# Where two large fill transfers are issued: at the front, or inside the attention stage

## The chip, the cores and the metric

The kernel runs on one core of a Trainium2 chip. The core has five engines, each with its own queue of instructions: TensorE (PE, matrix products; PEld are its weight loads), VectorE (DVE), ScalarE (ACT), GpSimd (POOL), and SyncE (SP), which computes nothing and issues transfers. Sixteen DMA engines carry out the transfers. The metric is the device time of one execution in microseconds (us). Before the change it is 2920.88 us, the median of three runs between 2917.49 and 2922.86.

## The reference

The input is x, 8 batches of 512 by 375 numbers. Five steps follow one another, on 3000 tokens (8 x 375) of width 256:

```
h = tok(x)                                    # DCT over 512, first 64 coefficients, times W, plus b, times alpha
h = h + attention(layernorm(h))               # 16 heads of 64, rope, causal softmax
h = h + experts0(layernorm(h))                # 16 experts of 128, 4 chosen per token, and a shared one
h = h + delta_scan_attention(layernorm(h))    # 16 heads of 16, a decaying sum over the tokens
h = h + experts1(layernorm(h))                # 8 experts of 1024, 2 chosen per token, and a shared one
```

All of it is in float32.

## The kernel before

The kernel keeps the hidden state, the normed state and its transpose in the on-chip memory throughout. Each engine has one program, and the stages are set apart by barriers numbered 1 to 8: `barrier(eng, k)` (line 304) drains the engine, adds one to a common semaphore and waits until all five engines have done so. So no engine goes on before the last of the five arrives, SP among them.

Stage 1 is the DCT step with the first layer norm, batch by batch. Stage 2, between barriers 1 and 2, is the first attention. It walks over units of one batch and one pair of heads (8 pairs in each of 8 batches); `walk_units` (line 356) writes batch 0 out, runs batches 1 to 6 in a loop over the batch with an inner loop over the middle pairs, and writes batch 7 out. In one step TensorE projects a unit (`project`, line 585), turns queries and keys (595), makes scores for the next unit (604), turns (613) and applies (622) the probabilities of another, and projects out (642); VectorE adds biases (1300, 1304, 1310), masks (1325) and divides (1331, 1334); GpSimd copies the batch's normed columns (`place_tile`, line 1110, at the start of each batch) and finishes rope (1116, 1117). No step of this stage issues or awaits a transfer once its weights are there.

For the weights, TensorE (line 579) and VectorE (1293) wait on the semaphore `load_attn` for five loads, and GpSimd (1100) on `load_rows` for six. GpSimd then clears two buffers (1102, 1103), which VectorE waits for, and copies the first batch's columns, which TensorE waits for.

The experts are fed through two row buffers in the chip's main memory: `xs0_dram` (109 slots of 128 rows) for the first, `xs_dram` (31 slots of 256 rows) for the second. A row is 257 numbers. Slots are not filled to the last row, so both buffers are first filled with one empty row, by a broadcast of `empty_row` to all rows: 14006.5 KB and 7967.0 KB. GpSimd waits for `slots0_empty` before it scatters the first experts' rows, behind barrier 3, and for `slots_empty` before it scatters the second experts' rows, behind barrier 6.

SP's program sets the order of the transfers. It issues the loads of stage 1 (lines 393 to 406), the eleven loads for attention and the rows (410 to 420), the two broadcasts (422, 423), and then takes part in barriers 1 and 2; behind barrier 2 come the loads for the routing (427 on).

Of the kernel before, what the change touches and what calls it, by code (L numbers as in the profile page):

```python
# [86 lines left out]
def build(nc, x, dct, tok_w, tok_b, tok_alpha, w_in, b_in, w_out, b_out, sincos, mask, ident_in,  # L87
# [3 lines left out]
    with ctx:  # L91
# [3 lines left out]
        def sem(name):  # L95
            return ctx.enter_context(nc.semaphore(name))
# [190 lines left out]
        def s(name):  # L287
            if name not in S:
                S[name] = sem(name)
            return S[name]  # L290
# [13 lines left out]
        def barrier(eng, k):  # L304

            eng.drain().then_inc(phase_done, 1)  # L306
            eng.wait_ge(phase_done, 5 * k)
# [81 lines left out]
        def _(sp):  # L389
# [29 lines left out]
            sp.dma_start(g1w[:, :, :], gate1_w).then_inc(s("load_rows"), 16)  # L419
            sp.dma_start(dest[:, :, :], dest_in).then_inc(s("load_rows"), 16)  # L420

            sp.dma_start(xs0_dram, empty_row.partition_broadcast(SLOTS0 * SR0)).then_inc(s("slots0_empty"), 16)
            sp.dma_start(xs_dram, empty_row.partition_broadcast(SLOTS * SR)).then_inc(s("slots_empty"), 16)
            barrier(sp, 1)
            barrier(sp, 2)

            sp.dma_start(R0.earlier, earlier).then_inc(s("load_route0"), 16)
# [1316 lines left out]
```

## Time and profile before

| what | us |
|---|---|
| median of three runs | 2920.88 |
| lowest and highest run | 2917.49, 2922.86 |
| profiled execution, first to last instruction (its span; the page gives no other time of it) | 2925.8 |
| TensorE busy in it | 2214.4 (76%) |
| VectorE busy | 1178.0 (40%) |
| ScalarE busy | 688.3 (24%) |
| GpSimd busy | 637.5 (22%) |

The profile shows one execution. A row of a timeline has the start, the duration, the engine, the line of the kernel, the operation, what it writes and reads, and how many instructions the row joins; square brackets hold the idle time of the engine just before, and what ended it. "issue" as the releaser means that the engine waited for nothing that the profile shows. A row of the waits has the engine and line that waited, the engine and line waited for, the total in us, the number of times and the longest. A trailing q, as in SPq, means the engine's instruction queue. The page cuts the span into 40 equal slices and writes the busy share of each in tenths. "PEclk" is the granted clock of TensorE as a share of its upper level, 2.4 GHz; 0.50 is the lower level, 1.2 GHz.

### The profile page before, as it was taken

To read this page: it belongs to the slowest core of one execution; us is meant where nothing else is said; L and a number is where in the kernel's file an instruction comes from. 1 tells how busy PE (TensorE), PEld (TensorE's weight loads), DVE (VectorE), ACT (ScalarE), POOL (GpSimd) and SP (SyncE) were. 2 spreads that over 40 slices of the span, in tenths; PEclk is the share of its full clock that TensorE was granted. 3 is DMA by queue.
4 is the path that set the end of the run, shared out by engine and by line. 5 is a ranking of instruction groups with operands and counts; after the bars stand their busy time and mean duration, and the time that the engine had idled before them with its cause. 6 is when DMAs were issued, how large, how long until landed. Compare 5 with 4: busy or idle time off the path is not lost.

```text
span 2925.8 us, 38476 instructions
## 1 busy us (share of the span) xinstructions
PE 2214.4 (76%) x10689; PEld 1729.8 (59%) x10690; DVE 1178.0 (40%) x3544; ACT 688.3 (24%) x1707; POOL 637.5 (22%) x849
## 2 busy tenths in 40 slices
PE   7000798999999998430788256789999999999970
PEld 6000576777777776420566134546668888888860
DVE  4000575777777776710344247841111111111112
ACT  1000233334334433100233134311111212112110
POOL 0000221222222221176444234316000101010100
PEclk9555899999999999575899677889999999999995
DMA  4745551000000000042344211113014444444413
GB/s 155 73 58 59 59 60 26 1 0 0 0 0 0 0 1 11 18 151 75 109 126 120 79 57 51 63 43 88 0 54 180 170 179 168 171 173 164 172 63 118
DMA packets 112896, 226.60 MB, mean 77 GB/s; under 512 B 22133, under 2 KB 92801, under 8 KB 104371
## 3 DMA queue, kind: packets, MB, share of 16 engines
q1 hardware_dynamic: 86176, 188.60, 24.0%
q0 software_dynamic: 26640, 37.13, 4.1%
q8 instruction: 27, 0.44, 0.1%
q14 instruction: 53, 0.43, 0.0%
HBM read 185.51 MB, written 66.49 MB: 86 GB/s over the span
## 4 chain that ended last, share of the span: by engine, by line
PE 39%; POOL 5%; DMA 5%; DVE 3%; issue 3%; SPq 2%; POOLq 1%; ACT 1%; PEldq 0%; PEld 0%; DVEq 0%; ACTq 0%
PE bank L889 15%; PE bank L899 7%; PE bank L681 5%; DMA arena<-expert_results 4%; PE bank L772 4%; POOL expert_rows L1149 3%; PE bank L694 3%; PE bank L787 1%; POOLq L306 1%; SPq L519 1%; ACT arena L1028 1%; PE bank L764 1%; SPq L460 1%; POOL arena L1181 1%; PE bank L554 1%
## 5 line engine op out<-in xcount | busy, mean ns | idle before, releaser
L585 PE MATMUL bank<-arena 128*125 128x384 f32 (+1 forms) x768 | 289.6, 501 | 238.3 <-POOL arena L1110 235.1
L889 PE MATMUL bank<-arena 128*128 128x256 f32 x1984 | 435.2, 380 | 0.8 <-issue 0.8
L889 PEld LDWEIGHTS bank<-arena 128*128 128x128 f32 x1984 | 375.7, 191 | 51.3 <-issue 1.2
L1653 DVE TENSOR_TENSOR arena<-bank,arena 128x256 f32<-128x256 f32 x248 | 105.4, 425 | 550.8 <-ACT arena L1061 550.8
L585 PEld LDWEIGHTS bank<-arena 128*125 128x125 f32 x768 | 132.0, 191 | 293.6 <-issue 241.7
L959 ACT ACTIVATE arena<-bank 125x125 f32<-125x125 f32 (+2 forms) x384 | 145.4, 379 | 478.8 <-PE bank L613 478.3
L622 PEld LDWEIGHTS bank<-arena 125*125 125x125 f32 x1536 | 223.4, 189 | 51.5 <-DVE normed L1334 8.5
L604 PE MATMUL bank<-arena 128*125 128x125 f32 (+2 forms) x768 | 228.4, 379 | 2.0 <-DVE arena L1318 1.6
L1116 POOL TENSOR_TENSOR arena<-arena 125x128 f32<-125x128 f32 x192 | 89.0, 463 | 630.3 <-DVE arena L1310 630.3
L899 PE MATMUL bank<-arena 128*128 128x256 f32 x992 | 219.2, 379 | 1.0 <-issue 1.0
L622 PE MATMUL bank<-arena 125*125 125x65 f32 (+1 forms) x1536 | 212.5, 261 | 6.5 <-DVE normed L1334 6.5
L899 PEld LDWEIGHTS bank<-arena 128*128 128x128 f32 x992 | 188.4, 190 | 26.9 <-issue 1.4
L1300 DVE TENSOR_TENSOR arena<-bank,normed 125x128 f32<-125x128 f32 (+1 forms) x192 | 56.0, 292 | 365.5 <-PE bank L585 364.0
L681 PE MATMUL bank<-normed_T,arena 128*128 (+1 forms) x432 | 188.1, 597 | 19.0 <-DVEq L306 17.3
L953 ACT ACTIVATE arena<-arena 125x125 f32<-125x125 f32 (+2 forms) x384 | 190.8, 497 | 14.7 <-DVE arena L1325 13.2
L1215 POOL DMA_INDIRECT expert_results<-arena,place x62 | 60.5, 976 | 597.3 <-ACT arena L1067 587.8
L1149 POOL DMA_INDIRECT expert_rows<-normed,row_of_choice x144 | 171.5, 1191 | 54.3 <-issue 52.1
L1325 DVE CUSTOM_DVE_ANT_0 arena<-bank,arena 125x125 f32<-125x125 f32 (+2 forms) x384 | 158.4, 413 | 34.1 <-issue 29.8
L1061 ACT ACTIVATE arena<-bank 128x256 f32<-128x256 f32 x248 | 95.0, 383 | 325.6 <-PE bank L889 325.6
L764 PE MATMUL bank<-ident,arena 128*128 128x128 f32 x218 | 44.1, 285 | 149.7 <-DMA arena<-expert_rows 131.8
L613 PE MATMUL bank<-ident,arena 125*125 125x125 f32 x768 | 152.0, 279 | 6.7 <-issue 5.4
L803 PE MATMUL bank<-normed_T,arena 128*128 128x375 f32 (+1 forms) x256 | 112.1, 594 | 59.4 <-ACT normed_T L932 34.3
(156 smaller groups left out, 3173.2 us busy)
## 6 DMA issues: line engine op xcount, KB each, us to landing
arena<-ffn_w_dram SPq DMA_DIRECT2D x31, 2048.0 KB, 7.8
arena<-ffn_w_dram SPq DMA_DIRECT2D x31, 1024.0 KB, 4.9
expert_rows<-empty_row_dram SPq DMA_DIRECT2D x1, 14006.5 KB, 252.8
arena<-expert_rows SPq DMA_DIRECT2D x109, 128.5 KB, 2.1
arena<-expert_results SPq DMA_DIRECT2D x32, 375.0 KB
expert_rows<-empty_row_dram SPq DMA_DIRECT2D x1, 7967.0 KB, 386.3
arena<-expert_rows SPq DMA_DIRECT2D x31, 257.0 KB, 3.2
arena<-ffn_w_dram SPq DMA_DIRECT2D x1, 6144.0 KB, 23.5
```

The costliest lines, as they stand in the source:

```text
L585: m = pe.matmul(bank[(w.par + t) % 2][0:P, 0:UW], xtb[:, c, t * P:(t + 1) * P], win[:, c, bass.ds(w.hp * UW, UW)], start=(c == 0), stop=(c ...
L604: pe.matmul(bank[4 + g % 2][0:P, 0:(qt + 1) * P], qT[:, w.par, h, qt * P:(qt + 1) * P], kT[:, w.par, 0:(qt + 1) * P], start=True, stop=Tru ...
L613: m = pe.transpose(bank[6][0:P, j * P:(j + 1) * P], pr[:, w.par, h, o:o + P], ident[0:P, 0:P])
L622: m = pe.matmul(bank[7][0:P, g * (HD + 1):(g + 1) * (HD + 1)], ptT[:, g % 2, j * P:(j + 1) * P], vv[:, bass.ds(w.hp, 1), j, h, :].rearrang ...
L681: m = pe.matmul(bank[bk + r][:, 0:GN], w(i, c, f), XT[:, c, bass.ds((2 * gg + j) * GN, GN)], start=(c == 0), stop=(c == DC - 1))
L772: m = pe.matmul(bank[2 + i % 2][0:SR0, 0:2 * F0].rearrange("p (w n) -> p w n", w=2), rowsT0[:, i % 2, c, :], w0[:, bass.ds(up_expert, 1), ...
L889: m = pe.matmul(bank[f % 2][:, q * SR:(q + 1) * SR], w(i, c, f), xsT[:, i, c, :], start=(c == 0), stop=(c == DC - 1))
L899: m = pe.matmul(bank[4 + 2 * i + a_][:, 0:D], shid[:, i, f, a_ * 128:(a_ + 1) * 128], w1_2(i, f), start=(f == 0), stop=(f == FC1 - 1))
L953: act.activation(pr[:, w.par, h, o:o + wd], sm[:, g % 2, 0:wd], ACT.Exp, bias=nmax[:, g % 2:g % 2 + 1], scale=-1.0).then_inc(s("exped"), 1)
L959: act.activation(ptT[:, g % 2, 0:wd], bank[6][0:P, 0:wd], ACT.Copy).then_inc(s("ptT_ready"), 1)
L1149: pool.indirect_dma_start(out=rows_dram, out_offset=bass.IndirectOffsetOnAxis(ap=places[:, k, t:t + 1], axis=0), in_=XN[:, t, :], in_offse ...
L1325: v.tensor_tensor_reduce(sm[:, g % 2, 0:wd], bank[4 + g % 2][0:P, 0:wd], mk[:, 3 * P - wd:3 * P], -SCALE, BIG, ALU.add, ALU.min, nmax[:, g ...
```

## The change

The two broadcasts leave the place in front of barrier 1. SP passes barrier 1, waits until the five attention loads and the six row loads have landed, and only then issues the broadcasts, in front of barrier 2.

```
             sp.dma_start(dest[:, :, :], dest_in).then_inc(s("load_rows"), 16)
 
+            barrier(sp, 1)
+
+            sp.wait_ge(s("load_attn"), 80)
+            sp.wait_ge(s("load_rows"), 96)
             sp.dma_start(xs0_dram, empty_row.partition_broadcast(SLOTS0 * SR0)).then_inc(s("slots0_empty"), 16)
             sp.dma_start(xs_dram, empty_row.partition_broadcast(SLOTS * SR)).then_inc(s("slots_empty"), 16)
-            barrier(sp, 1)
             barrier(sp, 2)
```

Nothing else is changed: the same transfers, the same sizes, the same consumers.

## Rows read from the trace of the kernel before

**Rows 1.** The page's forty slices of the span: TensorE and the DMA engines
```profile
PE   7000798999999998430788256789999999999970
DMA  4745551000000000042344211113014444444413
```

**Rows 2.** Waits between engines, whole span
```profile
POOL arena L1102 <- SPq L306: 301.7, 1, 301.7
PE bank L585 <- POOL arena L1110: 235.1, 1, 235.1
```

**Rows 3.** Timeline of SP's queue up to the routing loads
```profile
55.99 14.73 SPq L415 DMA_DIRECT2D bout_rows<-b_out_dram  x1
...
81.33 0.33 SPq L420 DMA_DIRECT2D dest<-dest_in_dram  x1
81.70 2.45 SPq L422 DMA_DIRECT2D expert_rows<-empty_row_dram  x1
84.19 217.85 SPq L423 DMA_DIRECT2D expert_rows<-empty_row_dram  x1
1160.96 0.28 SPq L427 DMA_DIRECT2D arena<-earlier_dram  x1
```

**Rows 4.** Timeline: the start of attention, and GpSimd's first scatter into a row buffer
```profile
302.52 1.35 POOL L1102 MEMSET arena<- 128x1500 f32 x1 [301.70 <-SPq L306]
...
304.53 2.25 PE L585 MATMUL bank<-arena 128*125 128x384 f32 x3 [235.10 <-POOL arena L1110]
...
1238.98 1.37 POOL L1149 DMA_INDIRECT expert_rows<-normed,row_of_choice  x1 [0.32 <-POOL normed L1146]
```

**Rows 5.** Line 306, SP's drains: ns min/median/max, first and last start
```profile
L306 SPq DRAIN  x8: 7/7/376, 302.1 to 2842.0; - x8
```

**Rows 6.** DMA issues of the page: KB, us from issue to landing
```profile
expert_rows<-empty_row_dram SPq DMA_DIRECT2D x1, 14006.5 KB, 252.8
expert_rows<-empty_row_dram SPq DMA_DIRECT2D x1, 7967.0 KB, 386.3
```

**Rows 7.** Windows of the front: last three columns PEclk, DMA share, GB/s
```profile
74.00:84.00 10.00, 0.00 (x0) 0.00 (x0) 0.00 (x0) 0.00 (x0) 0.00 (x0) 0.50 0.33 128
87.00:88.00 1.00, 0.00 (x0) 0.00 (x0) 0.00 (x0) 0.00 (x0) 0.00 (x0) 0.50 1.05 149
88.00:89.00 1.00, 0.00 (x0) 0.00 (x0) 0.00 (x0) 0.00 (x0) 0.00 (x0) 0.50 1.34 45
84.15:302.04 217.89, 0.00 (x0) 0.00 (x0) 0.00 (x0) 0.00 (x0) 0.00 (x0) 0.50 0.62 60
302.04:471.00 168.96, 144.82 (x766) 110.71 (x767) 109.40 (x356) 52.35 (x131) 41.46 (x90) 0.91 0.49 59
```

**Rows 8.** Windows: attention's batches 1 and 3, between GpSimd's line 1110 starts
```profile
394.01:516.37 122.36, 109.09 (x602) 86.30 (x601) 78.03 (x257) 40.51 (x104) 24.27 (x55) 0.92 0.40 38
618.68:721.02 102.34, 101.03 (x602) 80.47 (x601) 77.72 (x257) 40.64 (x104) 24.30 (x55) 1.00 0.00 0
```

**Rows 9.** Timelines of TensorE and VectorE: idle times ended by "issue"
```profile
352.05 1.01 PE L642 MATMUL bank<-arena,heads_T 128*125 x2 [6.08 <-issue]
418.53 2.92 PE L585 MATMUL bank<-arena 128*125 128x384 f32 x4 [3.16 <-issue]
445.88 0.57 PE L613 MATMUL bank<-ident,arena 125*125 125x125 f32 x1 [5.41 <-issue]
470.73 1.51 PE L595 MATMUL bank<-ident,arena 125*128 125x125 f32 x6 [4.70 <-issue]
...
447.47 0.42 DVE L1325 CUSTOM_DVE_ANT_0 arena<-bank,arena 125x250 f32<-125x250 f32 x1 [5.65 <-issue]
545.05 0.20 DVE L1331 RECIPROCAL arena<-bank 125x6 f32<-125x6 f32 x1 [2.82 <-issue]
```

**Rows 10.** Instruction queues (packets, MB, share): batch 1; from 471; batch 2; batch 3
```profile
q8 instruction: 5, 0.08, 0.3%
q8 instruction: 2, 0.03, 0.4%
q8 instruction: 1, 0.02, 0.1%
q14 instruction: 5, 0.04, 0.1%
```

## The prediction

> **What bounds the kernel now.** I read the forty slices of the page first. TensorE is empty in slices 1 to 3 while the DMA engines work [rows 1]; one slice is 73.1 us, so this is a hole of some 230 us near the front, and it is the only long one. The waits between engines say what ends it [rows 2]: GpSimd's first attention instruction (line 1102) is released by SP's line 306, which is the barrier, after 301.7 us, and TensorE's first projection (line 585) then waits for GpSimd. So the next view is SP's own queue [rows 3]. The reader is to see that SP finishes issuing the last of the ordinary loads at 81.33 + 0.33 = 81.66 us, issues the first broadcast in 2.45 us, and then sits inside the issue of the second one for 217.85 us, to 302.04. Only then does it come to barrier 1, and GpSimd starts at 302.52 [rows 4], 0.48 us later. TensorE's idle time before its first projection, 235.10 us before 304.53 [rows 4], begins at 69.4. The hole is therefore neither data nor compute, but an instruction on SP that stands ahead of a barrier of five engines.
>
> Two things the trace excludes. The barrier's drain on SP does not wait for the transfers: its row has a median of 7 ns and starts at 302.1 [rows 5], while the second broadcast lands only at 84.2 + 386.3 = 470.5 [rows 6]. And nothing in the attention stage needs the broadcasts: GpSimd's first use of the row buffers comes at 1238 us [rows 4].
>
> **The change part by part.**
>
> *Barrier 1 moves ahead of the two issues.* SP arrives at about 81.7 instead of 302.04. This cover gone, the next to be late are the loads themselves: GpSimd waits on line 1100 for all six row loads, TensorE and VectorE for the five attention loads. When they land has no row; I bound it. From 74 to 84 the DMA engines move 128 GB/s at a share of 0.33, about five of sixteen; at 87 to 88 they still move 149 GB/s, and from 88 on 45 GB/s [rows 7], which is what the broadcast alone does (60 GB/s over 84 to 302, same rows). So the loads end near 88; with 1 us for the semaphore, GpSimd starts at 89. Earliest is 82.2 (barrier alone: 81.66 + 0.48), latest I put at 96, as if the loads still lingered in the busy stretch behind 88. The shift is 302.5 − 89 = 213.5 us, between 206.5 and 220.3. I take 213.5, because the fall in GB/s at 88 is the nearest row.
>
> TensorE's clock adds nothing: the granted clock is already 0.50 (the lower level, 1.2 GHz) in 74 to 84, after TensorE stopped, and is 0.50 over 84 to 302 as well [rows 7]. Either way attention starts at the lower level.
>
> *The two issues move behind two waits and into the attention stage.* The waits on SP, for loads that attention needs anyhow, cost nothing. Behind them SP has the 2.45 + 217.85 us of issue, so it is free at about 310; what is queued behind it is barrier 2 and the routing loads (line 427), which run at 1161 now [rows 3] and would at about 960. Slack 650 us. The DMAs that the two issues start move about 5 us later, to 477, while GpSimd wants the first buffer at about 1238 − 200 = 1038. Also free.
>
> *What the moved transfers lie beside.* Now they run 218 us beside idle engines and 168 us beside attention; after the change all of their 388 us lie beside attention, about its first four batches instead of its first one and a half. This is the term that goes against the change. Batch 1, under the broadcast, takes 122.36 us, a batch without it 102.34 [rows 8]: 20.0 us more. The reason is in TensorE's and VectorE's rows: four waits of TensorE with the releaser "issue", which is to say with no data to wait for: 6.08, 3.16, 5.41 and 4.70 us, all before 471, none of that kind in the batches after, and VectorE waits of 5.65 us where the steady batches have 2.82 [rows 9]. The instruction queues tell the rest [rows 10]: queue 8 brings five packets in batch 1, one in batch 2 and none in batch 3, queue 14 five in a steady batch. Engines fetch code, and the fetch is late while the broadcast runs; queue 8 stops where TensorE's waits stop, so I take it for TensorE's. I price it so:
> - Batches 0 and 1 fetch the same new code under the same broadcast as now: 0 us, give or take 5.
> - Of queue 8's packets two in batch 1 come after 471 and one in batch 2 [rows 10], and no wait of TensorE stands behind them; they will be under the broadcast. From 0 to 3 × 6.08 = 18.2; I take 5, about one wait of the four seen.
> - VectorE's fetch in batches 2 and 3: 2 × (5.65 − 2.82) = 5.7 at least; other engines' fetches in those batches may show too, up to 2 × 20.0 = 40 if each batch lost what batch 1 lost. I take 7, since the steady batches' fetches are few and all but one hidden.
> Sum +12 us, with ends at −5 and, all at their worst together, 5 + 18 + 40 = +63.
>
> *The sum.* Against the profiled execution's own time: 2925.8 − 213.5 + 12 = 2724.3 us. The page gives no time around that span; it lies 4.9 us above the median of the runs, 2920.9, and I carry this difference over: 2724.3 − 4.9 = 2719.4, so 2719 us. Everything behind attention keeps its chain and slides forward whole: routing, the expert loops and the output wait for one another, not for a fixed time.
>
> **The rivals.**
> 1. *The broadcast takes more from attention.* Now about 26 us (6.1 in batch 0, 20.0 in batch 1) are lost in the 168 us of overlap [rows 8, 9]; at that rate 388 us cost 60, so 34 more: 2920.9 − 213.5 + 34 = 2741. For it: batch 2 and 3 will run under the broadcast from end to end. Against it: most of the waits belong to the first pass through a loop's code, and that is over in batch 2.
> 2. *The transfers cost attention nothing more.* If the late fetches are those of first passes alone, and the three of queue 8 and VectorE's come in time as they do now, the term is 0: 2920.9 − 213.5 = 2707. For it: one late fetch of VectorE is a thin row to go by. Against it: that fetch is one that every steady batch makes. The page DMA: Bandwidth & Descriptors of the Trainium skill, section Queues, rings and completion order, has each DMA engine take turns between its queues packet by packet, so that a fetch would wait for little more than one packet of the broadcast. The 20.0 us of batch 1 [rows 8] do not fit that.
> 3. *The change does not do what it says:* the long issue is not what holds the barrier, something else would at the same time; 2921 us. For it in the trace: nothing but that waits are put down to who came last. Against it: 302.04 and 302.52 are half a microsecond apart. The same page of the Trainium skill (DMA: Bandwidth & Descriptors), section Issuing engines are not separate DMA queues, calls the time to initiate a DMA usually small against the DMA itself; SP would then have passed the barrier early already, and moving the issues gives nothing. The 217.85 us disagree with it.
> 4. *Slower: a code fetch stuck behind the whole broadcast.* About 41 us into attention TensorE needs new code (the wait before 352.05, against a start at 304.53) [rows 4, 9]. After the change this falls near 132 us, with 345 us of broadcast still queued. If the fetch had to wait the queue out, attention would stand until 477: 2920.9 − 213.5 + 345 = 3052. It decides against the change as soon as one such wait passes 213.5 us. Against it: with 120 us of broadcast still to run at 352, the wait was 6.08.
>
> **How the numbers follow.** Forecast 0.70, its own range 2709 to 2735 (the term from 2 to 28, or the start two or three us off); rival 1 0.15; rival 2 0.10; rival 3 0.03; rival 4 0.02. The range of 2704 to 2744 takes nearly all of the forecast's chance, half of rival 1's and two thirds of rival 2's. Under 0.2% (5.8 us) a measurement of this kernel can't tell a change from none: faster 0.95, same 0.03, slower 0.02.
>
> **What would show it.** After the change: SP's barrier at about 82 and its two issues after 88, the second still over 200 us long; GpSimd's line 1102 at 87 to 91; TensorE's empty slices gone but for some 20 us; line 427 near 960; the broadcast landing near 477; batches 2 and 3 longer than 102.3 by 3 to 10 us each, with "issue" before TensorE or VectorE instructions, and batch 4 back at 102.3. It is wrong if line 1102 starts later than 96 (the loads land late), if the sum of the excess over 102.3 in batches 1 to 3 is far from 32 us, or if a stage behind attention changes its length by more than a few microseconds.

## The result, and the profile after

The changed kernel takes 2758.74 us (median of four runs, 2756.11 to 2761.69) against 2921.87 before: a ratio of 0.9442, interval 0.9428 to 0.9456, or 163 us less. It is faster, by less than the 202 us forecast, and 15 us outside the range. The profiled execution has a span of 2754.1 us where the one of before has 2925.8.

The page's forty slices (TensorE, TensorE's granted clock, the DMA engines) show the hole of [rows 1] nearly closed:

```profile
PE   7598869999999975009881567899999999999960
PEclk9799979999999977559995778899999999999985
DMA  5741555000000003224342112030045454545413
```

SP's queue in the timeline, which answers to [rows 3]; SP now issues the two broadcasts behind the barrier:

```profile
80.67 0.33 SPq L420 DMA_DIRECT2D dest<-dest_in_dram  x1
87.67 0.62 SPq L426 DMA_DIRECT2D expert_rows<-empty_row_dram  x1
88.35 215.38 SPq L427 DMA_DIRECT2D expert_rows<-empty_row_dram  x1
989.26 0.28 SPq L430 DMA_DIRECT2D arena<-earlier_dram  x1
```

The start of attention in the timelines, against [rows 4]:

```profile
87.70 1.35 POOL L1105 MEMSET arena<- 128x1500 f32 x1 [86.89 <-DMA dest<-dest_in_dram]
...
89.71 9.33 PE L588 MATMUL bank<-arena 128*125 128x384 f32 x20 [20.23 <-POOL arena L1113]
```

GpSimd starts at 87.70 instead of 302.52, released by the last row load, and the second issue is as long as ever but holds up nobody. From the routing loads to the end (989.26 to 2754.1, and 1160.96 to 2925.8 before) the two kernels take 1764.8 us each. So the whole difference lies in front of the routing: 214.8 us gained at the start, 43.1 us given back inside attention.

Where these 43.1 us went, the windows of the changed kernel by batch tell (batches 0 to 3, between GpSimd's copies of a batch's columns; [rows 8] has two of them before):

```profile
89.07:184.90 95.83, 84.64 (x420) 62.63 (x421) 64.75 (x207) 28.59 (x70) 24.59 (x56) 0.90 0.65 59
184.90:309.41 124.51, 107.77 (x602) 85.68 (x601) 77.91 (x257) 40.51 (x104) 24.30 (x56) 0.93 0.27 60
309.41:448.61 139.20, 107.84 (x602) 85.44 (x601) 77.84 (x257) 40.73 (x104) 24.29 (x56) 0.87 0.59 60
448.61:550.74 102.13, 101.03 (x602) 80.51 (x601) 77.66 (x257) 40.62 (x104) 24.29 (x56) 1.00 0.21 13
```

Before, batch 0 took 90.13 us, batch 1 122.36 and batches 2 and 3 102.3 each. Batch 0 lost 5.7 us more, batch 1 2.2, batch 2 36.9, batch 3 nothing. VectorE's timeline says why, in the same form as [rows 9]:

```profile
358.68 0.20 DVE L1334 RECIPROCAL arena<-bank 125x6 f32<-125x6 f32 x1 [19.18 <-issue]
...
378.56 0.29 DVE L1328 CUSTOM_DVE_ANT_0 arena<-bank,arena 125x125 f32<-125x125 f32 x1 [11.60 <-issue]
477.12 0.20 DVE L1334 RECIPROCAL arena<-bank 125x6 f32<-125x6 f32 x1 [2.65 <-issue]
```

At the place where a steady batch waits 2.8 us for nothing that the profile shows, batch 2 waits 19.18 us, and at a second place 11.60 us. These are waits for code: the DMA queues of the changed kernel in the windows 356.5 to 357.7 and 376.7 to 377.2, just ahead of the two ends, have one instruction packet each,

```profile
q14 instruction: 1, 0.01, 5.0%
q14 instruction: 1, 0.01, 4.3%
```

and queue 14 has none between them, nor from 339.5, where the first wait begins, to 356.5. The packets land 1.1 and 1.4 us before VectorE goes on. Both waits then show as TensorE's waits:

```profile
359.58 0.68 PE L625 MATMUL bank<-arena 125*125 125x65 f32 x2 [17.64 <-DVE normed L1337]
380.59 2.04 PE L645 MATMUL bank<-arena,heads_T 128*125 128x256 f32 x4 [11.35 <-DVE arena L1321]
```

Most of the rest of the 36.9 us is the lower clock behind such a wait (the granted clock is 0.50 in the window 345 to 360 and 0.87 over the batch, and TensorE is busy for 107.84 us instead of 101.03); 2.38 us are a late fetch of TensorE's own, before 329.41. In batch 3 the same wait is over at 477.12; the fill had landed at 88.35 + 383.2 = 471.6, so it came clear by 3 us, which is luck.

### The profile page after: what moved, and what is told of

Read it like the earlier page. It is cut to its first block, busy times and chain, and to the rows that moved or that the text cites. A ratio compares the mean times of both kernels' runs of the same rounds, so it can differ in the third digit from the quotient of the medians.

```text
span 2754.1 us, 38477 instructions
## 1 busy us (share of the span) xinstructions
PE 2219.1 (81%) x10689; PEld 1736.2 (63%) x10690; DVE 1177.1 (43%) x3544; ACT 688.2 (25%) x1707; POOL 637.6 (23%) x849
## 4 chain that ended last, share of the span: by engine, by line
PE 41%; POOL 5%; DMA 5%; issue 3%; DVE 3%; SPq 2%; POOLq 1%; ACT 1%; PEldq 0%; PEld 0%; DVEq 0%; ACTq 0%
PE bank L892 16%; PE bank L902 8%; PE bank L684 6%; DMA arena<-expert_results 4%; PE bank L775 4%; POOL expert_rows L1152 4%; PE bank L697 3%; PE bank L790 2%; POOLq L306 1%; SPq L522 1%; ACT arena L1031 1%; PE bank L767 1%; SPq L463 1%; POOL arena L1184 1%; PE bank L557 1%
## 5 line engine op out<-in xcount | busy, mean ns | idle before, releaser
L684 PEld LDWEIGHTS bank<-normed_T,arena 128*128 128x128 f32 x432 | 83.8, 195 | 119.5 <-issue 98.2
## 6 DMA issues: line engine op xcount, KB each, us to landing
expert_rows<-empty_row_dram SPq DMA_DIRECT2D x1, 7967.0 KB, 383.2
arena<-ffn_w_dram SPq DMA_DIRECT2D x1, 6144.0 KB, 23.7
```

Of the source, the lines that this page charges most:

```text
L684: m = pe.matmul(bank[bk + r][:, 0:GN], w(i, c, f), XT[:, c, bass.ds((2 * gg + j) * GN, GN)], start=(c == 0), stop=(c == DC - 1))
```

## The experiments

Three theories were held against each other. A: the engines fetch loop code late while the many small pieces of the fill are under way, and a steady batch pays through VectorE's fetch. B: the early batches lose the time by themselves, as first passes. C: the bytes moved beside attention cost the time. The runs of the first four and of the last four were on one chip each, where the kernel before takes 2903.34 and 2904.05 us, so ratios to it and intervals inside one trace are compared, rather than times with the 2758.74 above.

**One broadcast out of attention** (e1_second_later: the second one goes behind the expert weights of the routing stage).

```
-            sp.dma_start(xs_dram, empty_row.partition_broadcast(SLOTS * SR)).then_inc(s("slots_empty"), 16)
...
             barrier(sp, 3)
             sp.dma_start(w0, ffn0_w[0:E0].rearrange("e p n -> p e n")).then_inc(s("w0_ready"), 16)
+            sp.dma_start(xs_dram, empty_row.partition_broadcast(SLOTS * SR)).then_inc(s("slots_empty"), 16)
```

> The changed kernel with the second broadcast (7967 KB) issued behind the expert weights of the routing stage, so that only the first one, 247.6 us long, lies beside attention and is over near 336 us. Theory A (engines fetch loop code late while a fill runs; in a steady batch it is VectorE's fetch, some 28 us behind the batch's start): batch 2's fetch at 339 is just clear of the fill, VectorE's waits of 19.2 and 11.6 us fall to about 2.8 in all, batch 2 takes 102 to 106 us instead of 139.2, and the time is 2722 (2716 to 2735, the upper end if the second broadcast disturbs the scatter it now lies beside). Theory B (the early batches lose this time by themselves, as first passes through the code): batch 2 stays near 139 and the time near 2759.

Measured: 2797.42 us, ratio 0.9634 (0.9604 to 0.9664). Batch 2's window and VectorE's wait in it:

```profile
305.84:409.66 103.82, 101.25 (x602) 80.56 (x601) 77.75 (x257) 40.65 (x104) 24.28 (x55) 1.00 0.03 12
```

```profile
336.04 0.20 DVE L1334 RECIPROCAL arena<-bank 125x6 f32<-125x6 f32 x1 [2.84 <-issue]
```

In attention theory A is borne out and B is not: with the fill over, batch 2 takes 103.82 us. Attention as a whole is 38.7 us shorter than in the changed kernel (861.5 against 900.2), near what was expected. The time missed by 75 us, since I took the scatter stage for a free place. From the expert weights' issue to the first slot rows it takes 247.3 us (1027.98 to 1275.24) instead of 163.5 (1066.67 to 1230.19). GpSimd waits there for its scatters to land, and for "issue", at the longest:

```profile
1151.75 1.20 POOL L1152 DMA_INDIRECT expert_rows<-normed,row_of_choice  x1 [35.22 <-issue]
```

This wait is no code fetch as far as the trace tells: the only queues with packets in 1100 to 1153 are the fill's and the scatters', and no instruction packet comes.

```profile
q1 hardware_dynamic: 2808, 2.89, 90.9%
q0 software_dynamic: 1920, 1.94, 10.6%
```

So it is no case of theory A, and what GpSimd waited for stays open.

**Both broadcasts held back** (e2_late).

```
+            sp.wait_ge(s("po_made"), 30)
             sp.dma_start(xs0_dram, empty_row.partition_broadcast(SLOTS0 * SR0)).then_inc(s("slots0_empty"), 16)
             sp.dma_start(xs_dram, empty_row.partition_broadcast(SLOTS * SR)).then_inc(s("slots_empty"), 16)
```

> The changed kernel with both broadcasts held back until attention's batch 1 is nearly through (SP waits on the semaphore of the output projections), so that they lie beside batches 2 to 5, which are passes through code that has run before. Theory A: batches 0 and 1 get shorter by some 25 us in all, and each of three or four steady batches takes about 139 instead of 102 us; 2800 us (2775 to 2825), slower than the changed kernel. Theory B: batches 3 to 5 stay at 102, batch 2 at 139 or below; 2735 to 2760.

Measured: 2759.93 us, ratio 0.9511 (0.9480 to 0.9542). By the time alone this is B's number; the windows of batches 1 to 6 decide otherwise:

```profile
172.01:272.80 100.79, 100.79 (x602) 80.59 (x601) 77.77 (x257) 40.41 (x104) 24.30 (x56) 1.00 0.00 1
272.80:374.96 102.16, 101.02 (x602) 80.48 (x601) 77.72 (x257) 40.63 (x104) 24.29 (x55) 1.00 0.47 37
374.96:508.80 133.84, 104.99 (x602) 83.24 (x601) 77.83 (x257) 40.74 (x104) 24.29 (x56) 0.90 0.35 62
508.80:641.36 132.56, 105.81 (x602) 83.96 (x601) 77.82 (x257) 40.75 (x104) 24.29 (x55) 0.90 0.47 62
641.36:761.03 119.67, 103.44 (x602) 82.28 (x601) 77.75 (x257) 40.63 (x104) 24.29 (x56) 0.93 0.35 21
761.03:863.08 102.05, 101.04 (x602) 80.50 (x601) 77.72 (x257) 40.62 (x104) 24.32 (x56) 1.00 0.00 0
```

Here are a first pass without fill (batch 1: 100.79 us; 82.0 for batch 0) and three late, steady batches with it. VectorE's long wait comes in exactly these three:

```profile
420.19 0.20 DVE L1335 RECIPROCAL arena<-bank 125x6 f32<-125x6 f32 x1 [19.36 <-issue]
...
552.66 0.20 DVE L1335 RECIPROCAL arena<-bank 125x6 f32<-125x6 f32 x1 [18.00 <-issue]
...
685.01 0.20 DVE L1335 RECIPROCAL arena<-bank 125x6 f32<-125x6 f32 x1 [17.78 <-issue]
```

A second wait follows it in the first two of them, of 11.28 and 10.55 us, and none in batch 5, where the fill lands at 312.90 + 371.6 = 684.5. The fill was issued at 312, 11 us behind batch 2's own wait (2.68 us, over at 301.34), and batch 2 pays nothing. B falls. The time was no higher than the changed kernel's because the two first passes are 37.5 us cheaper without the fill (13.8 and 23.7), which I had put at 25, and batch 5 pays for one wait only.

**The same fill in eight-row pieces** (e3_eight_rows).

```
-            sp.dma_start(xs0_dram, empty_row.partition_broadcast(SLOTS0 * SR0)).then_inc(s("slots0_empty"), 16)
...
+            sp.dma_start(xs0_dram.rearrange("(a r) n -> a (r n)", r=8), empty_row.partition_broadcast(SLOTS0 * SR0 // 8))\
+                .then_inc(s("slots0_empty"), 16)
...
+    empty = np.tile(empty, 8)
```

The second broadcast is changed in the same way, with `SLOTS * SR // 8`.

> The changed kernel with the same fill made of blocks of eight rows (the empty row is handed in eight times over, 8224 bytes in one piece), so that there are 2736 pieces instead of 21888. If the rate of 60 GB/s is set by the number of pieces (54 a microsecond whatever else runs), the fill takes 100 to 150 us instead of 383 and ends inside batch 1. Theory A: batch 2 returns to 102 to 106 us and batch 1 loses less than its 22 us; 2700 to 2722. Theory C (the bytes moved beside attention cost the time, not late code): the same bytes at a higher rate cost the same 65 us, 2759. A fetch behind larger pieces may wait longer each time: then batches 0 and 1 lose more than the 28 us of now.

Measured: 2680.24 us, ratio 0.9232 (0.9203 to 0.9261), the fastest of all. The second issue takes 16.21 us, the second broadcast lands 80.0 us after its issue, and batch 0, which holds the rest of the fill, takes 82.83 us (first row; the second is batch 1):

```profile
88.47:171.30 82.83, 79.89 (x420) 59.26 (x421) 64.64 (x207) 28.73 (x70) 24.61 (x55) 0.96 0.70 272
171.30:272.08 100.78, 100.78 (x602) 80.57 (x601) 77.76 (x257) 40.42 (x104) 24.30 (x56) 1.00 0.00 1
```

At 272 GB/s beside it batch 0 loses 0.8 us against the 82.0 without fill, so C falls: the same bytes at four times the rate cost next to nothing. The change's cost hung on how the fill was cut, in 21888 pieces or in 2736. No steady batch lies under this fill, so what it would do to VectorE's fetch there is left to a later run. This run also gives the attention stage without loss, 826.3 us from GpSimd's first copy to the routing loads (88.47 to 914.75). By it the kernel before lost 30.8 us there (857.1) and the changed one 73.9 (900.2).

**Eight DMA engines instead of sixteen** (e4_eight_engines).

```
-            sp.dma_start(xs0_dram, empty_row.partition_broadcast(SLOTS0 * SR0)).then_inc(s("slots0_empty"), 16)
...
+            sp.dma_start(xs0_dram.rearrange("(a r) n -> a r n", a=8), empty_row.partition_broadcast(SLOTS0 * SR0).rearrange("(a r) n -> a r n", a=8)).then_inc(s("slots0_empty"), 16)
```

The second broadcast is changed in the same way.

> The changed kernel with both broadcasts laid out so that they run on eight DMA engines instead of sixteen. If the fetch is late because its packet stands behind the fill's packets on one DMA engine, then the engines whose fetches use a free one wait no longer and the others wait the same or longer: single waits of TensorE (2.4 to 8.3 us) or VectorE (19.2 us) fall to under 3 us, others stay or grow; 2700 to 2790, the place of the waits tells. If memory as a whole answers late, all waits stay about as they are, and the time near 2759 as long as the fill still takes about 383 us.

**Four DMA engines** (e8_four_engines: the same edit with a=4).

> Small pieces as in the changed kernel, but on four DMA engines. With eight, the pieces went out at the same rate (54 to 60 GB/s) and TensorE's waits were gone, VectorE's down from 19.2 to 12. If a fetch is late only where its own DMA engine carries the fill, VectorE's waits go too (to 2.8 us) unless its engine is one of these four, and attention takes 826 to 830 us; 2680. If they come from a supply of pieces common to all engines, they stay at 12 us or more in each covered batch; 2705 or more. If four engines can't carry 54 pieces a microsecond, the fill gets longer than 383 us and covers more batches.

Measured: 2711.02 us with eight, ratio 0.9338 (0.9308 to 0.9367), and 2694.84 with four, 0.9273 (0.9247 to 0.9298). TensorE has no wait of over 1 us for "issue" in either, and batches 0 and 1 take 82.9 and 100.8 us in both, within 1 us of what they take with no fill beside them in e2_late. Batches 2 and 3 both pay. The window of batch 2 and VectorE's first wait in it, with eight engines:

```profile
273.03:391.98 118.95, 105.92 (x602) 83.60 (x601) 77.84 (x257) 40.74 (x104) 24.31 (x56) 0.93 0.48 56
```

```profile
310.93 0.20 DVE L1334 RECIPROCAL arena<-bank 125x6 f32<-125x6 f32 x1 [12.03 <-issue]
```

and with four:

```profile
273.23:382.50 109.27, 102.48 (x602) 81.58 (x601) 77.74 (x257) 40.65 (x104) 24.35 (x56) 0.97 0.23 54
```

```profile
307.44 0.19 DVE L1334 RECIPROCAL arena<-bank 125x6 f32<-125x6 f32 x1 [8.34 <-issue]
```

The DMA share of 0.48 and 0.23 fits a fill that keeps eight and four of sixteen engines busy. The fill runs at much the same rate, 54 to 62 GB/s, on sixteen, eight and four engines, so it isn't their number that limits it; the wait falls with it, 19.18, 12.03 and 8.34 us. In all, attention loses 34 us with eight engines (860.5) and 13 with four (839.6), against 73.9 with sixteen. For TensorE the clean case of a free engine came out; for VectorE neither did: its wait didn't go all at once, nor did it stay.

The trace has a number that goes further. In a covered batch the code packets follow one another, each late by itself. These are the fill's packets between the code packet that ends VectorE's wait and the next one, in batch 2 on sixteen, eight and four engines, and in batch 3 of the run e5_eight_rows_on_fetch below (windows 357.58 to 376.79, 309.82 to 320.71, 306.17 to 312.38, and 405.59 to 411.12):

```profile
q1 hardware_dynamic: 1078, 1.11, 38.6%
q1 hardware_dynamic: 593, 0.61, 48.8%
q1 hardware_dynamic: 314, 0.32, 24.1%
q1 hardware_dynamic: 200, 1.64, 71.9%
```

Shared out evenly over the engines of the fill, that is 67, 74 and 79 of the small pieces for each engine, and 12.5 of the large ones. So a fetch took as long as one engine needed for 67 to 79 small pieces, which would explain why fewer engines at the same total rate make it shorter. That the fetch stands in line behind the pieces of its own engine is argued from this, and not shown: the trace doesn't tell which engine carried a packet.

**Eight-row pieces at the front** (e6_eight_rows_front: the kernel before, with the edit of e3).

> The kernel before, with both broadcasts at the front ahead of barrier 1 as there, but made of blocks of eight rows. If SP's long issue is a matter of the number of pieces, it shrinks from 217.9 us to about 16.2, as in the run with eight-row blocks in the attention stage; SP then reaches the barrier near 98.5 instead of 81.7, attention starts near 99 instead of 88.5 and loses next to nothing to the fill: 2690 us (2686 to 2698), so that the move by itself would be worth some 10 us and not 163. If SP's issue is bound by the bytes, it stays over 100 us and the time is 2780 or more.

Measured: 2693.82 us, ratio 0.9271 (0.9246 to 0.9296). SP's second issue and GpSimd's start in the timeline:

```profile
83.26 16.50 SPq L424 DMA_DIRECT2D expert_rows<-empty_row_dram  x1
```

```profile
100.24 1.35 POOL L1104 MEMSET arena<- 128x1500 f32 x1 [99.42 <-SPq L306]
```

The issue's length was a matter of pieces too: 217.85 us became 16.50. With such pieces the move is worth 13 us, not 163: GpSimd starts at 100.24, against 87.11 in e3_eight_rows, and attention behind it takes 826 us in both (they ran on different chips, so their traces are compared).

**Eight-row pieces over VectorE's fetch** (e5_eight_rows_on_fetch: e3 with SP waiting on `po_made` for 40).

> Blocks of eight rows, issued late (SP waits on the output projections, to about 376 us), so that the fill of some 80 us lies over VectorE's fetch in batch 3, some 28 us into it, which the other run with such blocks left clear. If a fetch is late by the many small pieces that stand in line, it waits under 6 us here instead of 18 to 19, batch 3 takes 102 to 108 us and the time is within 8 us of the run with the fill at the front of attention (2680 to 2688). If it is late by the bytes that move beside it, now at four to five times the rate, it waits 18 us or more and batch 3 takes 120 to 135: 2698 to 2713.

Measured: 2686.34 us, ratio 0.9248 (0.9222 to 0.9273). Batch 3, with the fill issued at 375.44 over its fetch:

```profile
374.97:482.13 107.16, 102.65 (x602) 81.77 (x601) 77.69 (x257) 40.65 (x104) 24.36 (x55) 0.98 0.53 210
```

```profile
406.90 0.20 DVE L1337 RECIPROCAL arena<-bank 125x6 f32<-125x6 f32 x1 [6.06 <-issue]
```

Covered by the same bytes in larger pieces, the wait is 6.06 us, just above the bound of 6 set for A and a third of 18 to 19, and there is no second one; the batch loses 5 us instead of the 32 of e2_late's batch 3. The batch and the whole time lie within the bounds set for A. So the small pieces make a fetch late, and not the bytes moved beside it.

**The changed kernel again** (e7_changed_again, no edit).

> The changed kernel once more, beside the others of this call: ratio to the kernel before 0.944 as at first, and in its trace a batch 2 of about 139 us with VectorE's waits of about 19 and 11 us, if these are fixed by the program's own timing and not by chance.

Measured: 2747.85 us, ratio 0.9453 (0.9426 to 0.9479), batch 2 136.05 us, VectorE's waits 19.16 and 10.68. So they come again in the same program on a second chip, and aren't chance.

## Why the prediction was wrong, point by point

- *What bounds the front.* Right, and rival 3, that something else held the barrier, is out: it waited for SP's issue and for nothing else.
- *The start, 213.5 us.* Right: 302.52 − 87.70 = 214.8. What was late next were the loads, as said.
- *SP's queue, barrier 2 and the landing cost nothing.* Right: routing loads and all behind them kept their distances, the landing came at 471.6 (forecast 477).
- *Batches 0 and 1: 0 us, give or take 5.* 5.7 and 2.2, 7.9 in all: 2.9 beyond that bound. TensorE's wait in batch 0 became 8.27 us from 6.08. e2_late shows what the two really pay, 13.8 and 23.7 us; but the kernel before paid most of it already.
- *Queue 8's three packets, 5 us.* TensorE's own late fetch in batch 2 cost 2.38 us, and batch 1 was 2.2 us longer in all. Right in kind, and less than forecast.
- *The step that failed: "VectorE's fetch in batches 2 and 3: 2 × (5.65 − 2.82) = 5.7 at least", where I took 7, "since the steady batches' fetches are few and all but one hidden".* It measured 36.9 us in batch 2 (2.38 of them TensorE's) and nothing in batch 3. The 5.65 us were no fetch of VectorE at all. They stand before a mask (line 1325), the 2.82 before a reciprocal (line 1331), so the difference compares two different instructions. The mask waits in the program for TensorE's scores (line 604), and in the kernel before these ended at 446.24 + 1.04 = 447.28, 0.2 us before VectorE went on at 447.47. Queue 14 brought no packet between 412.2 and 450.3; queue 8 brought two, TensorE's:

```profile
446.24 1.04 PE L604 MATMUL bank<-arena 128*125 128x250 f32 x2
q8 instruction: 2, 0.03, 0.3%
```

So no row of the kernel before shows a steady fetch of VectorE under the fill, and the price was taken from a wait for data that stood behind TensorE's late code; "issue" as the releaser didn't exclude that. A covered steady fetch costs 18 to 19 us at one place (19.18 here, and three batches of e2_late) and about 11 at another (11.60 here, and two of them). The second is one of those that the prediction called hidden: hidden without the fill, exposed under it. The upper end for a batch came from batch 1's 20.0 us, and that was too low as well. By the prediction's own sign, the excess over 102.3 in batches 1 to 3 is 58.9 us and not 32. Its worst case for attention, +63, would have held the 43.1; the stated range left it out.

The page Advanced Engine Details and Errata of the Trainium skill, section ISA Cache, gives TensorE 128 KB for code and the other engines 32 KB. The trace agrees as far as it goes: queue 8 falls silent after batch 2 while queue 14 brings five packets in every batch [rows 10], and VectorE waits in every steady batch. That VectorE's loop outgrows its store was not measured by itself.
- *Carrying the 4.9 us over.* The runs lay 4.9 us below the span before, and 4.6 above it after. Of the 39.3 us between 2719.4 and 2758.7, 9.5 come from there, 31.1 from attention (43.1 against 12), less 1.3 at the start. In the four runs after, a run's time lies 2.1 to 2.2 us above its own span. By this estimate the profiled execution before took some 2928 us, more than any of its timed runs: its rows describe an execution some 6 us longer than the median, and in which stage these lie isn't shown.
- *Rival 1* named 2741 from a rate, 26 us lost per 168 us of overlap. Nearer in size, wrong in kind: e2_late and e3_eight_rows show no loss by the microsecond, only fetches that are covered or not. *Rival 2*, no cost in attention, and *rival 4*, a fetch that waits out the whole queue, fell on both sides of it: the longest covered fetch was VectorE's, of 19 us.
- The prediction held that the 20.0 us of batch 1 do not fit the packet-by-packet turns of the DMA engines. The page DMA: Bandwidth & Descriptors of the Trainium skill, section Queues, rings and completion order, lets one packet of a queue hold typically 9 to 17 descriptors and at most 64. Taking a descriptor for one piece of the fill, the 67 to 79 small pieces counted per engine and fetch are near that ceiling, and the 12.5 large ones lie in the typical range. So the late fetches don't speak against the rule; how many pieces a packet of this fill held, no run shows.

## What to carry to other kernels

An issue that blocks its queue ahead of a barrier costs all engines its length; moving it behind the barrier gives that back, but look first at why it is long: here eight times fewer, larger pieces cut the block from 217.85 us to 16.50 and a covered batch's loss from 32 us to 5. When a background transfer is put beside a loop, look in the profile for engines that fetch code in every pass and price that wait from a pass where nothing else stands still. That a wait is one for code is told by an instruction packet that lands just ahead of its end; the releaser "issue" alone doesn't tell. "No transfer in this stage" doesn't mean that it needs no DMA.

## What the runs showed of the hardware that was not expected

- A fill of 1028-byte pieces in main memory ran at 54 to 62 GB/s whether on 4, 8 or 16 DMA engines, and in 8224-byte pieces at 272 GB/s.
- One late code fetch of VectorE cost 19.18, 12.03 and 8.34 us beside a fill on 16, 8 and 4 engines at that rate, and 6.06 beside larger pieces on 16; 2.6 to 2.9 with no fill. Each fetch that followed took the time of 67 to 79 small pieces on one engine (an even share).
- The kernel before ran 18 us faster on the later chips (2903 and 2904 against 2922), the changed one 11 (2748 against 2759); SP's second issue took 206.39 us there and 215.38 on the first.
